# Two score blocks of 32 attention heads as three f32r products each, and the ternary weights' pieces in mid-step

## What was changed

For heads 8 to 39, ScalarE copies the rotated q (its last 256 queries) and k into f32r tiles (the high parts), VectorE subtracts these from the originals (the rests), and TensorE makes the blocks of 384 and 512 keys from these tiles as three f32r products each instead of one f32 product. The new copies stand behind the expert's exponential in ScalarE's step, the subtractions behind the second output addition in VectorE's. Separately, `ternarize` moves from the end of its step to the point behind VectorE's copy of pT, and `count_weights` to the point ahead of ScalarE's copy of ctxT. The new tiles lie where other tiles lie that are not alive in these steps.

```diff
+SPLIT_HEADS = range(PER, 40)
+SPLIT_Q = S // 2
...
+        split_parts = [sb("qh0", [P, SPLIT_Q], F32R), sb("ql0", [P, SPLIT_Q], F32R), sb("kh0", [P, S], F32R), sb("kl0", [P, S], F32R)]
...
+        def score_parts(g):
+            return split_parts if g in SPLIT_HEADS else None
+        def splits_through(g):
+            return g - SPLIT_HEADS[0] + 1
...
@@ ScalarE, attend
+                if score_parts(g):
+                    qh, _, kh, _ = score_parts(g)
+                    for n, (high, t) in enumerate(((qh, qr[:, SPLIT_Q:S]), (kh, kr[:]))):
+                        act.wait_ge(roped, 2 * g + n + 1)
+                        nc.scalar.copy(high[:], t).then_inc(qk_high, 1)
                 if project and j % 2 == 0:
                     copy_values(g, j, 1)
                 if inner or 2 <= g <= STEPS + 1:
                     if shared:
                         shared_exp(j, 0)
+                    step = PER * (i - COMBINE_AT) + j - 4
+                    if 0 <= step < 2 * TPARTS:
+                        count_weights(step // TPARTS, step % TPARTS)
                     act.wait_ge(ctx_ps, g - 1)
@@ ScalarE, iteration
-                    step = PER * (i - COMBINE_AT) + j - 4
-                    if isinstance(i, int) and 0 <= step < 2 * TPARTS:
-                        count_weights(step // TPARTS, step % TPARTS)
@@ VectorE, point
+                step = PER * (i - COMBINE_AT) + j - 4
+                if n == 4 and 0 <= step < 2 * TPARTS:
+                    ternarize(step // TPARTS, step % TPARTS)
@@ VectorE, attend
                 if j % 2 and (inner or g >= 5):
                     add_outputs(g, j, 1, combine)
+                if score_parts(g):
+                    qh, ql, kh, kl = score_parts(g)
+                    for n, (rest, t, high) in enumerate(((ql, qr[:, SPLIT_Q:S], qh), (kl, kr[:], kh))):
+                        dve.wait_ge(qk_high, 2 * splits_through(g) - 1 + n)
+                        v.tensor_tensor(rest[:], t, low(high[:]), ALU.subtract).then_inc(qk_low, 1)
@@ VectorE, chores
-            for n in range(2 * TPARTS):
-                step = 4 + n
-                chores[COMBINE_AT + step // PER, step % PER] = lambda n=n: ternarize(n // TPARTS, n % TPARTS)
@@ TensorE, attend
-                        mm(ps[:, 3 * 512 + c:3 * 512 + c + n], qr[:, qb * P:(qb + 1) * P], kr[:, 0:n], start=True, stop=False)
+                        o = ps[:, 3 * 512 + c:3 * 512 + c + n]
+                        if qb < 2 or not score_parts(g - 1):
+                            mm(o, qr[:, qb * P:(qb + 1) * P], kr[:, 0:n], start=True, stop=False)
+                        else:
+                            qh, ql, kh, kl = score_parts(g - 1)
+                            if qb == 2:
+                                pe.wait_ge(qk_low, 2 * splits_through(g - 1))
+                            cols = slice((qb - 2) * P, (qb - 1) * P)
+                            mm(o, qh[:, cols], kh[:, 0:n], start=True, stop=False)
+                            mm(o, qh[:, cols], kl[:, 0:n], start=False, stop=False)
+                            mm(o, ql[:, cols], kh[:, 0:n], start=False, stop=False)
```

More of the change, by code:

```diff
@@ L210, in build @@
         hot.close()
+        parts_first = ExitStack()
+        phase[0] = parts_first
+        split_parts = [sb("qh0", [P, SPLIT_Q], F32R), sb("ql0", [P, SPLIT_Q], F32R), sb("kh0", [P, S], F32R), sb("kl0", [P, S], F32R)]
+        parts_first.close()
         phase[0] = ctx
@@ L368, in build @@
         turn_taken = sem("turn_taken")
+        qk_high, qk_low = sem("qk_high"), sem("qk_low")
         EO_STORED = 16 * (1 + EPAIRS)
```

## The computation

```python
q, k = split_heads(x @ Wq), split_heads(x @ Wk)        # 4 batches, 16 heads, 512 x 128
scores = jnp.einsum('bhqd,bhkd->bhqk', rope(q), rope(k)) / sqrt(128)
attn = softmax(where(causal, -1e30, scores))
...
def ternarize(W, threshold=0.05):                      # W1 (1024 x 256) and W2 (256 x 1024)
    absW = jnp.abs(W)
    mask = absW > threshold * jnp.max(absW)
    alpha = jnp.sum(jnp.where(mask, absW, 0.0)) / jnp.maximum(jnp.sum(mask), 1)
    return alpha * jnp.sign(W) * mask
```

## The kernel as it stood

| | |
|---|---|
| median of 3 runs | 1347.14 us (1341.13 to 1354.38) |
| profiled execution | 1346.18 us, span 1344.4 us, granted clock 0.946 |
| busy over the span | PE 1191.1 us (89%), DVE 876.5 (65%), ACT 669.1 (50%), POOL 687.5 (51%) |
| 150 to 640 us (steps 8 to 39, with experts) | PE busy 478.62 of 490, DVE 299.06, ACT 240.47, clock 0.99 |
| 640 to 770 us | PE 126.36 of 130, DVE 109.96, ACT 56.97, clock 1.00 |
| 820 to 950 us (ternary pieces within) | PE 120.09 of 130, DVE 91.91, ACT 78.94, clock 0.99 |

### One profiled run, no edit

One profiled execution on the slowest core, in us unless ns is written; L12 is line 12 of the kernel. 1 busy time (PEld: TensorE's weight loads), 2 busy tenths in 40 slices (PEclk: granted clock), 3 DMA queues, 4 the chain that ended last, 5 costly groups with the idle time before them and its releaser, 6 DMA issues. The chain is left out here.

```text
span 1344.4 us, 20687 instructions
## 1 busy us (share of the span) xinstructions
PE 1191.1 (89%) x7312; PEld 882.6 (66%) x7312; DVE 876.5 (65%) x1504; ACT 669.1 (50%) x1407; POOL 687.5 (51%) x704
## 2 busy tenths in 40 slices
PE   3959789999999999999999999899985888788785
PEld 2737667777777777777877777666763555555452
DVE  5386755565665665656888876667765656757364
ACT  2325444555445445455444446565525557384642
POOL 1246444554545555545766567667843426253425
PEclk9789889999999999999999999999997889899796
DMA  6000022211212221130131113223300000000001
GB/s 223 1 0 1 1 87 85 74 52 60 100 53 76 83 73 56 45 115 13 40 133 40 40 30 74 35 33 63 53 12 0 1 1 1 1 1 1 1 1 63
DMA packets 27848, 61.33 MB, mean 46 GB/s; under 512 B 5729, under 2 KB 12386, under 8 KB 27490
## 3 DMA queue, kind: packets, MB, share of 16 engines
q1 hardware_dynamic: 18690, 38.58, 8.4%
q0 software_dynamic: 7760, 21.11, 7.3%
q10 hardware_dynamic: 1296, 0.31, 0.1%
HBM read 51.60 MB, written 8.39 MB: 45 GB/s over the span
## 5 line engine op out<-in xcount | busy, mean ns | idle before, releaser
L531 POOL TENSOR_SCALAR pr<-pr,rl 128x128 f32<-128x128 f32 (+3 forms) x256 | 205.4, 814 | 3.9 <-DVE rl L1074 3.2
L524 POOL TENSOR_TENSOR qs<-qs,rope_q 128x512 f32<-128x512 f32 x64 | 82.5, 1289 | 232.0 <-ACT qs L718 232.0
L702 ACT ACTIVATE pr<-ps,nmax 128x128 f32<-128x128 f32 (+3 forms) x256 | 132.6, 526 | 137.3 <-DVE nmax L1059 137.1
L1597 PE MATMUL ps<-kr,qr 128*128 128x128 f32 (+3 forms) x512 | 179.8, 474 | 0.0
L1654 PE MATMUL ps<-pT,vt 128*128 128x512 f32 (+3 forms) x512 | 152.2, 437 | 16.2 <-DVE pT L1103 14.1
L1654 PEld LDWEIGHTS ps<-pT,vt 128*128 128x128 f32 x512 | 94.0, 191 | 72.7 <-issue 33.3
L595 POOL TENSOR_SCALAR_AFFINE_SELECT sq<-sq 128x512 f32<-128x512 f32 (+1 forms) x48 | 54.0, 1126 | 167.8 <-ACT sq L775 167.8
L1059 DVE TENSOR_REDUCE nmax<-ps 128x1 f32<-128x128 f32 (+3 forms) x256 | 113.9, 484 | 38.7 <-PE ps L1598 33.6
L1583 PE MATMUL ps<-wo,ctxT 128*128 128x256 f32 x512 | 125.2, 388 | 11.1 <-DVE acc L990 11.1
L738 ACT COPY ctxT<-ps 128x512 f32<-128x512 f32 x64 | 37.6, 587 | 187.9 <-PE ps L1654 187.9
L1069 DVE TENSOR_TENSOR qr<-ps,rope_q 128x512 f32<-128x512 f32 x64 | 44.1, 689 | 129.1 <-ACT qs L718 57.0
(11 more groups left out here) (232 smaller groups left out, 2914.9 us busy)
## 6 DMA issues: line engine op xcount, KB each, us to landing
wgu<-in_wgu SPq DMA_DIRECT2D x32, 384.0 KB, 3.3
wraw<-in_wqkv SPq DMA_DIRECT2D x9, 768.0 KB, 4.5
wdn<-in_wdn SPq DMA_DIRECT2D x32, 192.0 KB, 3.5
expert_rows<-eo POOLq DMA_DIRECT2D x32, 128.0 KB, 3.2
acc<-in_x SPq DMA_DIRECT2D x4, 512.0 KB, 6.4
xn_rows<-xn SPq DMA_DIRECT2D x4, 512.0 KB, 3.4
wo<-in_wo SPq DMA_DIRECT2D x8, 256.0 KB, 2.6
grow<-expert_rows,slot POOLq DMA_INDIRECT x96, 3.8
```

Source lines behind the costliest of these rows:

```text
L524: nc.gpsimd.tensor_tensor(t[:], t[:], table[:, 1, :], ALU.mult).then_inc(crossed, 1)
L531: nc.gpsimd.tensor_scalar(row, row, rl[:, qb:qb + 1], 1.0, ALU.mult, ALU.mult).then_inc(norm_rdy, 1)
L702: nc.scalar.activation(pr[(j - 1) % 2][:, c:c + n], ps[:, 3 * 512 + c:3 * 512 + c + n], ACT.Exp, bias=nmax[:, qb:qb + 1], accum_out=lsum[: ...
L1597: mm(ps[:, 3 * 512 + c:3 * 512 + c + n], qr[:, qb * P:(qb + 1) * P], kr[:, 0:n], start=True, stop=False)
```

## Timing with the edit

New time over old: 0.9916, so faster.

The changed kernel takes 1335.58 us (median of 16 runs, 1331.76 to 1343.32) against 1345.79 us of the kernel before (16 runs beside it, 1339.26 to 1354.92): a ratio of 0.9916, 95% interval 0.9899 to 0.9934. That is 0.84% faster, 10 to 11 us. (Ratios here are estimated over all runs; the quotient of the two medians is 0.9924.) The profiled execution took 1341.44 us, at the slow end of its spread.

What follows compares the result with a forecast made beforehand. The prediction took TensorE to bound the expert steps. From 1347 us it took 11.5 us for the scores and 4 us for the ternary move, giving about 1332 us, range 1323 to 1342.

Steps and rivals of the forecast that it cites:

- the ternary move: Steps with ternary pieces: moving ScalarE's three passes off the step's end gives back about half of TensorE's waits, 4 us (2 to 6).
- TensorE bounds the expert steps: Between 150 and 640 us TensorE is busy 478.62 of 490 us; VectorE and ScalarE mostly wait for it.
- The saving of a head: Blocks of 384 and 512 keys as f32r products: 0.30 to 0.40 us a head, 10 to 13 us over 32 heads.
- the change of kind: TensorE's score blocks: changing between kinds of products takes up to 0.1 us off the 0.40 us a head.
- No gain given back elsewhere in the step: Expert steps: the added copies and subtractions bring no new wait worth 1 us in total.
- the slack of the parts: Expert steps: VectorE adds about 1.1 us within 1.66 us idle, so parts are ready before TensorE's third block.
- The rival, parts handed over late and 1361 us: TensorE waits some 0.8 us ahead of the third block in 32 steps, 26 us, giving 1361 us; chance of slower 0.05.

## Afterwards

### Why the prediction was right in total, and which steps of it missed

The prediction was 1332 us in a range of 1323 to 1342, with 0.55 for faster by over 1% and 0.40 for within 1%. The time is 1335.58 us, in the range and on the other side of the 1% line, at a ratio of 0.9916. The saving was foretold too large: 15.5 us (11.5 for the scores, 4 for the ternary move) against 11.7 us in the steps of the traces and 10.2 us between the medians. The range was wide enough for this miss.

**Main cause.** The kernel is faster because TensorE, which bounds the expert steps, spends about 0.25 us less on the scores of a head, now that the blocks of 384 and 512 keys are three f32r products each instead of one f32 product: steps 9 to 39 shrank from 439.20 to 431.51 us, 7.7 us. Another 4.0 us came from steps 52 to 61 (133.12 to 129.11 us), where TensorE's waits fell from 9.8 to 6.1 us because VectorE makes the signs of the ternary weights earlier in its step. With the scores changed alone the kernel took 1342.13 us against 1347.23, ratio 0.9937 (0.9908 to 0.9966); with the ternary pieces moved alone 1342.69 us, ratio 0.9956 (0.9926 to 0.9987).

**TensorE bounds the expert steps: right.** With the high parts and rests made as in the change but the products left as plain f32, steps 9 to 39 took 439.19 us against 439.20. A microsecond more on each of two engines in every step cost nothing, and the wait for the parts never came last.

**The saving of a head: right mechanism, wrong size.** An f32 product of 512 columns takes 0.92 us and an f32r product 0.23, a factor of four. The Trainium skill, "FP8 and Floating Point Precision", section "TensorE Precision Notes", states that true FP32 is four passes through the array. With 0.92 against 0.23 us the trace agrees. By these rows, three f32r products in place of each f32 product should save 0.40 us in a head's two blocks, and the prediction took off up to 0.1 for changing between kinds of products: 0.30 to 0.40 us, 10 to 13 us in all. Measured were 0.25 us and 7.7 us. The term that was too small is the change of kind. The first f32r product behind a bf16 mask takes 0.31 us with 512 columns and 0.26 with 384, its neighbours 0.23 and 0.18; that is 0.08 us, twice a head, 0.16 together, and 0.40 less 0.16 is 0.24. With both masks put behind both blocks, the second of these products took 0.22 us: it is the mask ahead that makes it slow, and not the new block. The row was there before the change: the first projection product, also behind a mask, took from 404.45 to 404.77, 0.32 us, while the prediction used only its neighbours. It is not a matter of bf16 either: behind plain f32 products of 128 columns (the transposes of gx) the first f32r product of 256 columns takes 0.20 us (404.87 to 405.07 after the change), its neighbours 0.12.

What lies behind the 0.08 us was not isolated by a run, but the records of the weight loads point at it. Within a run of f32r products, a product's load starts as its predecessor starts (after the change, the load of a third product at 414.92 and the second product at 414.91). At the head of a run behind a mask the first load starts only 0.04 us ahead of its own product, the second follows 0.12 us behind it, and so starts 0.08 us after its predecessor (414.68 and 414.60). The Trainium skill, "TensorE: Matmul & The Clock Gate", section "LDWEIGHTS (loading the stationary operand)", puts a weight load at the number of columns over 1.2, in ns; for 128 columns the estimate is 107 ns. The trace agrees in that these two loads start 0.12 us apart, and f32r products of only 64 columns in layer 0 0.11 us apart (54.05 and 54.16 after the change), hardly less than the 0.12 of 256 columns. The mask product holds TensorE for 0.04 us, so an estimated load of 107 ns under it would stick out by some 0.07 us. That fits, but no run here shows that the loads are the cause.

**No gain given back elsewhere in the step: right, but by luck.** The prediction looked at the slack of the parts and at none of the chain from scores to maxima, exponentials, rotation of k and the copy that the expert's products wait for. With the masks of both blocks moved behind the second block, this chain made even steps 13.75 us instead of 13.57, 0.18 us longer, though TensorE took 0.08 us less for the two blocks.

**The ternary move: right size by luck, wrong engine.** Foretold were 4 us, about half of two of TensorE's waits, since ScalarE's three passes would leave the chain ahead of the exponentials, with VectorE's order counted as neutral. Steps 52 to 61 became 4.0 us shorter, and TensorE's waits in them fell from 9.8 to 6.1 us. But with only VectorE's operations moved and ScalarE's passes left at the end of the step, they fell to 6.0 us too. VectorE made the signs last in its step; ScalarE stood 2.10 us for them and then ran its passes while the row maxima were already there. What delays ScalarE is when its input comes, and not where its passes stand: VectorE's place in the order, which the prediction took for neutral, was what paid. With VectorE's half alone these steps even took 127.17 us, 1.9 us less than with both halves, but in that trace alone the granted clock did not fall in them, so this is no measure of what ScalarE's half is worth.

**The rival, parts handed over late and 1361 us:** it did not happen; in all 32 heads the rests were ready 1.1 to 1.9 us before TensorE came to the third block.

**What the profiled spans hide.** They differ by 5.0 us only, as the unchanged layer 1 took 5.4 us more in the trace after. Of this, 5 us lie in one stretch of the same work (370 and 369 matmul records): 55 us at a granted clock of 1.00 before, 60 us at 0.88 after. Over the seven traces of this study, layer 1 took 347.1 to 354.7 us with the same code.

### What to carry to other kernels

Price a replacement from the distance between starts in a row of the same neighbourhood, with the first product of a run counted apart: many short runs of f32r products between products of another kind pay a toll at the head of each run. Where an engine does side work at the end of its step, look at when its input comes; moving the producer ahead may be the whole gain. And compare like stretches of two traces by a marker that each step has: here like steps repeat to 0.01 or 0.02 us within a trace and between traces, and a gain of 0.25 us a step is read off one trace, while whole runs scatter by 10 us.

### What the runs showed of the hardware

A run of f32r products that follows a bf16 product of 128 columns starts with one that takes 0.08 us longer (0.31 against 0.23 us with 512 columns, 0.26 against 0.18 with 384). Behind a plain f32 product it is the same 0.08 us (0.20 against 0.12 with 256 columns), and behind another f32r product there is none (0.22 to 0.23 with 512 columns). And in stretches of the same code the granted clock fell in one execution and not in another: steps 62 to 65 took 46.86 us before the change and 48.36 us in the trace with the ternary move alone, where the clock was 0.76 between 968 and 975 us. In step 55, the eight products behind a wait of 2.43 us took 3.43 us at the lower level of the clock (1.2 GHz, a granted clock of 0.50), and behind a wait of 1.70 us, in the trace with VectorE's half of the ternary move alone, 1.99 us at the higher one (2.4 GHz). The whole of layer 1 differs by up to 7.6 us between traces; in the one stretch compared above, 5 us of it come with a granted clock of 0.88 instead of 1.00.
